# Second attention: exponentials of the first score bank taken head by head by ScalarE, from PSUM

## Chip, cores and metric

The kernel runs on one core of one Trainium2 chip. The metric is device time in microseconds (us) of one execution. TensorE, VectorE, ScalarE, GpSimd and SyncE run programs of their own and meet at semaphores. In the rows PE is TensorE, PEld its weight loads, DVE VectorE, ACT ScalarE, POOL GpSimd and SP SyncE.

## What is computed

A block of a gated model over x, 2 x 1024 tokens of 256 values: an attention onto 64 context rows with a top-32 choice, a quantised feed-forward layer, a second attention onto the same context, and a layer of 8 experts of which each token takes 2. The change lies in the second attention (16 heads of 16 values, 64 keys, mask with one row of keys per token):

```python
def xattn(query, key, value, mask):          # query: normalised x
    q, k, v = proj(query, wq, bq), proj(key, wk, bk), proj(value, wv, bv)
    scores = einsum('bhqd,bhkd->bhqk', q, k) / sqrt(DK)
    scores = where(mask == 0, -inf, scores)
    p = softmax(scores)                      # over 64 keys
    return einsum('bhqk,bhkd->bhqd', p, v) @ wo.T + bo

x = x + tanh(g_xattn[1]) * xattn(layernorm(x), ctx, ctx, mask)
x = x + tanh(g_ffn[1]) * experts(layernorm(x))   # the top 2 of 8 experts for each token
```

## The kernel before, in words

The 2048 tokens are 16 tiles of 128. The second attention is one software-pipelined loop; in pass `it` each engine works on several tiles at once, always in the same order, written out by hand in each engine's program.

TensorE (`stages`, L1035) does in pass `it`: the scores of tile it+1 (`attention_scores`, L978: two mask products and the head products, eight heads of 64 keys into bank 0 and eight into bank 1), the transposes of the probabilities of tile it (`probs_transpose`, L992, eight of 128 x 128), the queries of tile it+2, the expert gate's scores of tile it-3, the output projection of tile it-1 (`project`), the transposes of the second attention's normalised input (x2, tile it+3, L945) and of the experts' input (x3, tile it-2, L954), and the values of tile it. After some passes come the prefix sums of an expert group. Before the loop stand the last products of the feed-forward layer, and the first three passes are mixed with those.

ScalarE (loop at L1276): normalises x3 of tile it-2 (L1285, rows say L1109, the helper), copies the transposed probabilities of tile it out of PSUM (L1292), normalises x2 of tile it+4, copies the queries of tile it+2 with their bias (L1309) and the gate scores (L1313), copies the transposes of x2 (tile it+3, L1322) and of x3 (tile it-2, L1327); the one wait for the x3 transposes stands ahead of the x2 copy, at L1317. Last comes the exponential of tile it+1 (`exponentials`, L1272): one activation over 1024 columns, in place in `EB`.

VectorE (loop at L1816): reciprocal and product that finish the attention output of tile it-1 (L1827, L1828), work of the expert choice in some passes (`choose`, `mark_best`, `sum_choices`, `ranks`, `slots`, `weights`, by groups of tiles), then `masked_scores` of tile it+1 (L1698): the maximum of each head in both banks, negated (`nmax`, L1707), and the scores plus that, written to `EB` in SBUF (L1710, two instructions of 512 columns); then the sum into x (L1848) and its statistics (L1384, L1385).

GpSimd adds an output bias to x (L660), makes the normalisation factor of each x3 tile (L485 to L488) and issues the scatters of the expert table (L672), two for each tile, once VectorE has given the slots of a group. SyncE stores the normalised tokens. The expert stage begins after the last scatter.

Semaphores around the change: `scores1` (scores of a tile are in both banks), `diff1` (both subtractions done: the banks are free for the next tile, and ScalarE may take the exponential), `exp1` (probabilities in `EB`, TensorE may transpose), `p1_tr` (transposes done). `attention_scores` of tile t waits for `diff1` of tile t-1, since both use banks 0 and 1.

Of the kernel before, what the change touches and what calls it, by code (L numbers as in the profile page):

```python
# [5 lines left out]
ALU = mybir.AluOpType  # L6
ACT = mybir.ActivationFunctionType
AX = mybir.AxisListType
# [6 lines left out]
P = 128  # L15
# [11 lines left out]
def flamingo_kernel(nc, x, ctx_in, fside, mask, g_xattn, g_ffn, gamma0, beta0, clip_x, clip_down, w_gate, w_up,  # L27
                    w_down, wq, bq, wk, bk, wv, bv, wo, bo, gate_w, w1, b1, w2, b2, ln_g, ln_b, out):
    B, S, D = x.shape
    S2 = ctx_in.shape[1]  # L30
    I = w_gate.shape[0]
    E, _, F = w1.shape
    NT = B * S // P
# [6 lines left out]
    GT = NT // NG  # L40
# [3 lines left out]
    HC0, HC1 = H0 // DC, H1 // DC  # L44
# [34 lines left out]
    with ExitStack() as stack:  # L79
# [3 lines left out]
        def sem(name):  # L83
            return stack.enter_context(nc.semaphore(name))


        PS = [stack.enter_context(nc.psum_tensor(f"bank{i}", [P, 512], F32)) for i in range(8)]
        X = sb("X", [P, NT, D])
# [4 lines left out]
        EB = EPB[:, 0:2]  # L93
        PB = EPB[:, 2:4]
        xn_t = sb("xn_t", [P, 2, D])
# [46 lines left out]
        nmax = sb("nmax", [P, 2, H1])  # L142
# [182 lines left out]
        rs2_ready = sem("rs2_ready")  # L325
        xn2_ready = sem("xn2_ready")
        x2_tr = sem("x2_tr")
# [2 lines left out]
        q1_ready = sem("q1_ready")  # L330
        scores1 = sem("scores1")
        diff1 = sem("diff1")
        exp1 = sem("exp1")
        p1_tr = sem("p1_tr")
        p1T_ready = sem("p1T_ready")
# [372 lines left out]
        def _(pe):  # L708
# [62 lines left out]
            for it in range(NT + 1):  # L771
                if it + 1 < NT:
                    queries0(it + 1)
                t = it - 1
# [203 lines left out]
            def attention_scores(t):  # L978
                pe.wait_ge(q1_ready, t + 1)
                if t >= 1:  # L980
                    pe.wait_ge(diff1, t)
                for r in range(2):
                    rows = slice(r * RW, (r + 1) * RW)
                    matmul(PS[r][:], maskT[rows, t], keys_id[rows].rearrange("p h k -> p (h k)"), stop=False)
                for c in range(DC):
                    for r in range(2):
                        rows = slice(r * RW, (r + 1) * RW)
                        last = matmul(PS[r][:, c * D:(c + 1) * D], qT[rows, t % 2, c],
                                      K1[rows, t // TB, c, r * D:(r + 1) * D], start=False, stop=(c == DC - 1))
                last.then_inc(scores1, 1)  # L990
# [109 lines left out]
        def _(act):  # L1100
# [7 lines left out]
            def normalise(dst, src, which, t):  # L1108
                return nc.scalar.activation(dst, src, ACT.Identity, scale=rs[:, which, t:t + 1], bias=nb[:, which, t:t + 1])  # L1109
# [160 lines left out]


            def exponentials(t):  # L1272
                act.wait_ge(diff1, t + 1)
                nc.scalar.activation(EB[:, t % 2], EB[:, t % 2], ACT.Exp).then_inc(exp1, 1)

            for it in range(-4, NT + 5):  # L1276
                for g, (t0, t1) in enumerate(GROUPS):
                    if it == t1 + 4:

                        act.wait_ge(dexp_in, g + 1)  # L1280
                        nc.scalar.activation(rt[:, 1, t0:t1], rt[:, 0, t0:t1], ACT.Exp).then_inc(dexp_out, 1)
                t = it - 2
                if 0 <= t < NT:
                    act.wait_ge(rs3_ready, t + 1)
                    normalise(XN[:, t], X[:, t], 4, t).then_inc(xn3_ready, 1)  # L1285
                t = it
                if 0 <= t < NT:
                    act.wait_ge(p1_tr, t + 1)
                    if t >= 2:
                        act.wait_ge(pv1, t - 1)  # L1290
                    for j in range(2):
                        last = nc.scalar.activation(PB[:, t % 2, j * 512:(j + 1) * 512], PS[2 + j][:], ACT.Copy)  # L1292
                    last.then_inc(p1T_ready, 1)
                t = it + 4
                if 0 <= t < NT:
                    act.wait_ge(rs2_ready, t // GT + 1)
                    if t >= 2:
                        act.wait_ge(x2_tr, t - 1)
                    normalise(xn_t[:, t % 2], X[:, t], 3, t).then_inc(xn2_ready, 1)

                tq, tg = it + 2, it - 3
                if 0 <= tg < NT:
                    act.wait_ge(gate_ps, tg + 1)
                if 0 <= tq < NT:
                    act.wait_ge(q1_ps, tq + 1)
                    if tq >= 2:
                        act.wait_ge(scores1, tq - 1)
                    for c in range(DC):
                        last = nc.scalar.activation(qT[:, tq % 2, c], PS[5][:, c * P:(c + 1) * P], ACT.Identity,  # L1309
                                                    scale=float(DH1) ** -0.5, bias=bq4[:, c:c + 1])  # L1310
                    last.then_inc(q1_ready, 1)
                if 0 <= tg < NT:
                    nc.scalar.activation(gs[:, 0, tg], PS[5][:, D:D + E], ACT.Copy).then_inc(gate_ready, 1)  # L1313

                t2, t3 = it + 3, it - 2
                if 0 <= t3 < NT:
                    act.wait_ge(x3_tr, t3 + 1)  # L1317
                if 0 <= t2 < NT:
                    act.wait_ge(x2_tr, t2 + 1)
                    if t2 >= 2:  # L1320
                        act.wait_ge(q1_ps, t2 - 1)
                    nc.scalar.activation(xT[:, t2 % 2].rearrange("p c n -> p (c n)"), PS[4][:, 0:D],  # L1322
                                         ACT.Copy).then_inc(x2T_ready, 1)
                if 0 <= t3 < NT:
                    if t3 >= 2:
                        act.wait_ge(gate_ps, t3 - 1)
                    nc.scalar.activation(x3T[:, t3 % 2].rearrange("p c n -> p (c n)"), PS[4][:, D:2 * D],  # L1327
                                         ACT.Copy).then_inc(x3T_ready, 1)
                if 0 <= it + 1 < NT:
                    exponentials(it + 1)  # L1330
# [43 lines left out]
        def _(dve):  # L1374
# [3 lines left out]
            def link(ins):  # L1378
                n_step[0] += 1
                ins.then_inc(dve_step, 1)  # L1380
                dve.wait_ge(dve_step, n_step[0])
# [316 lines left out]
            def masked_scores(t):  # L1698

                u = t % 2  # L1700
                dve.wait_ge(scores1, t + 1)
                if t >= 2:
                    dve.wait_ge(p1_tr, t - 1)
                E3 = EB[:, u].rearrange("p (r h k) -> p r h k", r=2, h=HC1)
                S3 = [PS[r][:].rearrange("p (h k) -> p h k", h=HC1) for r in range(2)]
                for r in range(2):
                    last = V.tensor_reduce(nmax[:, u, r * HC1:(r + 1) * HC1], S3[r], AX.X, ALU.max, negate=True)  # L1707
                link(last)
                for r in range(2):
                    last = V.tensor_tensor(E3[:, r], S3[r],  # L1710
                                           nmax[:, u, r * HC1:(r + 1) * HC1].unsqueeze(2).to_broadcast([P, HC1, S2]),
                                           ALU.add)
                last.then_inc(diff1, 1)

            dve.wait_ge(prefilled, 16 * 3)
            for k in ROUND_VECTOR:
# [235 lines left out]
```

## Time and profile before

| what | us |
|---|---|
| median of 3 runs (577.45 to 581.29) | 579.56 |
| profiled execution, its own time | 580.11 |
| its span from first to last instruction | 578.0 |
| VectorE busy | 441.9 (76%) |
| TensorE busy, matmuls | 446.4 (77%) |
| ScalarE busy | 347.1 (60%) |
| GpSimd busy | 335.7 (58%) |

The profile is that of one execution. A busy time is the sum of an engine's instructions; a share of the span is a mean over stages that are limited by different engines. Times in rows count from the start of the span. Matmul ends are modelled, so the start of an instruction is the safer end of a row.

### The profile page before, as it was taken

The numbers are of one execution on the slowest core, as the hardware profiler recorded it, in microseconds if no ns is written. First come the engines' busy times: TensorE is split into PE (matmuls) and PEld (weight loads), VectorE is DVE, ScalarE is ACT, GpSimd is POOL, SyncE is SP. The second block draws the span as 40 slices with busy tenths as digits, with TensorE's granted clock in tenths as the row PEclk, the third lists the DMA queues.
The fourth block names the chain that finished last, engine by engine and source line by source line (L and its number), as shares of the span: only waits on it lengthen the run. The fifth ranks groups of instructions, "written<-read, shape, count | busy, mean of one in ns | idle before, by whom it ended". The sixth has DMA issues, their size and how long they took to land.

```text
span 578.0 us, 11713 instructions
## 1 busy us (share of the span) xinstructions
PE 446.4 (77%) x3070; PEld 352.2 (61%) x3073; DVE 441.9 (76%) x2041; ACT 347.1 (60%) x927; POOL 335.7 (58%) x574
## 2 busy tenths in 40 slices
PE   3657695787785788679997987629999999999900
PEld 2445474565564333357886866514999999999900
DVE  6999999999993479867999999870356565666626
ACT  3564897676666598715776654221677777777600
POOL 7467767867865143554331455474377777777630
PEclk9985577555565799977999899657999999999965
DMA  9950200100000000009920000001122222222139
GB/s 240 260 113 19 60 20 21 36 19 19 2 1 2 0 1 1 1 16 359 381 93 20 21 20 21 19 12 28 39 69 73 74 75 73 74 66 71 55 121 346
DMA packets 49807, 42.51 MB, mean 74 GB/s; under 512 B 29288, under 2 KB 43280, under 8 KB 49360
## 3 DMA queue, kind: packets, MB, share of 16 engines
q1 hardware_dynamic: 44256, 29.40, 17.3%
q0 software_dynamic: 4768, 10.28, 5.7%
q10 hardware_dynamic: 720, 2.10, 0.9%
q8 instruction: 26, 0.43, 0.3%
q14 instruction: 37, 0.30, 0.2%
HBM read 32.07 MB, written 9.70 MB: 72 GB/s over the span
## 4 chain that ended last, share of the span: by engine, by line
DVE 59%; PE 12%; issue 9%; POOL 8%; ACT 5%; DVEq 3%; DMA 3%; SPq 0%; POOLq 0%; ACTq 0%
PE bank L710 11%; DVE R L1424 7%; DVE EPB L1430 6%; DVE oT L1827 5%; POOL rsx L695 4%; DVE wT L1902 3%; DVE nmax L1707 3%; DVE o_t L1891 3%; DVE st L1915 2%; DVEq L1889 2%; DVE EPB L1710 2%; DVE tmp L1910 2%; DMA WR<-result 2%; POOL rsx L694 2%; DVE EPB L1413 1%
## 5 line engine op out<-in xcount | busy, mean ns | idle before, releaser
L710 PEld LDWEIGHTS bank<-xT,EPB 128*128 128x128 f32 x624 | 75.6, 192 | 3.5 <-issue 1.6
L710 PE MATMUL bank<-xT,EPB 128*128 128x128 f32 x624 | 76.1, 275 | 1.1 <-ACT xT L1358 1.1
L710 PE MATMUL bank<-R,K 128*128 x312 | 73.6, 379 | 0.0
L485 POOL TENSOR_SCALAR rs<-mv 128x1 f32<-128x1 f32 (+1 forms) x68 | 16.3, 239 | 78.4 <-DVE mv L1385 32.7
L710 PEld LDWEIGHTS bank<-R,K 128*128 128x128 f32 x312 | 56.3, 190 | 6.1
L1902 DVE SCALAR_TENSOR_TENSOR wT<-tmp,mvx,R 128x256 f32<-128x256 f32 x39 | 19.7, 504 | 43.5 <-POOL rsx L695 43.5
L1424 DVE MAX8 R<-EPB 128x8 f32<-128x32 f32 x512 | 52.4, 175 | 0.1
L703 POOL DMA_INDIRECT wT<-tokens,tab x39 | 41.4, 1062 | 15.5 <-DMA tab<-slot_table 8.1
L688 POOL DMA_INDIRECT result<-wT,tab x39 | 40.0, 1025 | 12.1 <-issue 10.6
L710 PE MATMUL bank<-K,xT 128*128 128x256 f32 x64 | 31.3, 640 | 20.3 <-ACT xT L1135 20.3
L1355 ACT ACTIVATE EPB<-WR 128x1024 f32 x39 | 42.1, 1078 | 6.3 <-DVE tile_r L1879 6.1
L1346 ACT ACTIVATE K<-bank,b1T 128x128 f32<-128x128 f32 x156 | 44.3, 372 | 1.1 <-PE bank L710 1.1
L486 POOL TENSOR_TENSOR rs<-rs,minus_half 128x1 f32<-128x1 f32 (+1 forms) x68 | 41.6, 611 | 5.7
L710 PE MATMUL bank<-V,EPB 128*128 128x66 f32 x128 | 28.5, 395 | 19.2 <-ACT EPB L1165 19.2
L1358 ACT ACTIVATE xT<-bank 128x256 f32<-128x256 f32 x39 | 15.0, 384 | 47.1 <-PE bank L1068 47.1
L1430 DVE MATCH_REPLACE8 EPB<-R,EPB 128x32 f32<-128x32 f32 x256 | 41.7, 175 | 0.0
L710 PEld LDWEIGHTS bank<-V,EPB 128*128 128x128 f32 x128 | 25.7, 298 | 24.6 <-ACT EPB L1165 24.6
L1180 ACT ACTIVATE EPB<-bank,nmax 128x64 f32<-128x64 f32 x128 | 38.1, 322 | 3.9 <-DVE nmax L1457 3.9
L1109 ACT ACTIVATE XN<-X,nb,rs 128x256 f32<-128x256 f32 x32 | 19.0, 595 | 30.8 <-POOL nb L488 30.8
L672 POOL DMA_INDIRECT slot_table<-pair,slot x32 | 31.5, 983 | 9.5 <-issue 8.9
L710 PEld LDWEIGHTS bank<-K,xT 128*128 128x128 f32 x64 | 17.8, 306 | 28.9 <-ACT xT L1135 26.3
L710 PE MATMUL bank<-ones_b,ident_b 128*128 128x512 bf16 x87 | 24.7, 449 | 11.2 <-DVE tile_r L1879 5.7
(270 smaller groups left out, 1280.8 us busy)
## 6 DMA issues: line engine op xcount, KB each, us to landing
WR<-in_fside_Bx8xSxS_dram SPq DMA_DIRECT2D x16, 256.0 KB, 3.2
WR<-in_L_ffn_w_dram SPq DMA_DIRECT2D x2, 2048.0 KB, 12.1
R<-in_L_ffn_w_dram SPq DMA_DIRECT2D x2, 2048.0 KB, 21.4
X<-in_x_dram SPq DMA_DIRECT2D x4, 512.0 KB, 5.5
tokens<-XN SPq DMA_DIRECT2D x16, 128.0 KB
WR<-result SPq DMA_DIRECT2D x3, 512.0 KB, 7.1
WR<-result ACTq DMA_DIRECT2D x3, 512.0 KB, 7.5
out_dram<-X SPq DMA_DIRECT2D x3, 512.0 KB, 6.3
```

Source lines behind the costliest of these rows:

```text
L486: link(nc.gpsimd.tensor_tensor(r, r, minus_half[:, 0:t1 - t0], ALU.pow))
L672: nc.gpsimd.indirect_dma_start(out=table[:, :], out_offset=bass.IndirectOffsetOnAxis(ap=slot[:, k, t:t + 1], axis=0), in_=pair[:, k, t], i ...
L688: nc.gpsimd.indirect_dma_start(out=y_d[:, :], out_offset=result(k), in_=y_t[:, k % NY], in_offset=None).then_inc(y_stored[k % NY], 16)
L703: nc.gpsimd.indirect_dma_start(out=xt[:, k % NXT], out_offset=None, in_=xn_d[:, :], in_offset=token(k)).then_inc(ld_xt[k % NXT], 16)
L710: return nc.tensor.matmul(out, lhsT, rhs, start=start, stop=stop)
L1180: last = nc.scalar.activation(e0[:, u, h * S2:(h + 1) * S2], PS[u][:, h * S2:(h + 1) * S2], ACT.Exp, bias=nmax[:, u, h:h + 1], accum_out=s ...
L1346: last = nc.scalar.activation(hT[:, k % 2, c * P:(c + 1) * P], PS[1 + k % 2][:, c * P:(c + 1) * P], ACT.Gelu, bias=b1T[:, bass.ds(e, 1), c])
L1355: nc.scalar.activation(w1c[:, k % 2], w1s[:, bass.ds(e, 1)].rearrange("p a c f -> p (a c) f"), ACT.Copy).then_inc(w1c_ready, 1)
L1424: last = V.max(tops[:, a, h, 8 * r:8 * r + 8], halves[:, t % 2, a, h])
L1430: last = V.match_replace(halves[:, t % 2, a, h], tops[:, a, h, 0:8], halves[:, t % 2, a, h], LOWEST)
L1827: link(V.reciprocal(out, PS[6][:, D:2 * D]))
L1902: link(V.scalar_tensor_tensor(y_t[:, j % NY], tmp[:, v], mvx[:, v, 0:1], flat(lgs[:, bass.ds(e, 1)]), ALU.subtract, ALU.mult))
```

## The change

Of the two score banks of a tile, the second is treated as before: VectorE takes the maximum, subtracts, and ScalarE takes the exponential in `EB` (now 512 columns in one activation). For the first bank VectorE only takes the maximum and posts it (`nmax1`); ScalarE then takes the exponential of each of the eight heads from PSUM, with the head's negated maximum as the activation's bias, 64 columns each, and posts `half_exp1` after the eighth. TensorE's scores of the next tile wait for `half_exp1` as well as for `diff1`. On ScalarE the normalisation of x2 moves ahead of the copies of the transposed probabilities. Line numbers behind the change are shifted by up to some 10.

```diff
             def attention_scores(t):
                 pe.wait_ge(q1_ready, t + 1)
                 if t >= 1:
+                    pe.wait_ge(half_exp1, t)
                     pe.wait_ge(diff1, t)
...
             def exponentials(t):
+                u = t % 2
+                act.wait_ge(nmax1, t + 1)
+                for h in range(HC1):
+                    last = nc.scalar.activation(EB[:, u, h * S2:(h + 1) * S2], PS[0][:, h * S2:(h + 1) * S2], ACT.Exp,
+                                                bias=nmax[:, u, h:h + 1])
+                last.then_inc(half_exp1, 1)
                 act.wait_ge(diff1, t + 1)
-                nc.scalar.activation(EB[:, t % 2], EB[:, t % 2], ACT.Exp).then_inc(exp1, 1)
+                nc.scalar.activation(EB[:, u, 512:1024], EB[:, u, 512:1024], ACT.Exp).then_inc(exp1, 1)
...
+                t = it + 4
+                if 0 <= t < NT:
+                    act.wait_ge(rs2_ready, t // GT + 1)
+                    if t >= 2:
+                        act.wait_ge(x2_tr, t - 1)
+                    normalise(xn_t[:, t % 2], X[:, t], 3, t).then_inc(xn2_ready, 1)
                 t = it
                 if 0 <= t < NT:
                     act.wait_ge(p1_tr, t + 1)
...
-                t = it + 4
-                if 0 <= t < NT:
-                    act.wait_ge(rs2_ready, t // GT + 1)
-                    if t >= 2:
-                        act.wait_ge(x2_tr, t - 1)
-                    normalise(xn_t[:, t % 2], X[:, t], 3, t).then_inc(xn2_ready, 1)
...
-                E3 = EB[:, u].rearrange("p (r h k) -> p r h k", r=2, h=HC1)
                 S3 = [PS[r][:].rearrange("p (h k) -> p h k", h=HC1) for r in range(2)]
-                for r in range(2):
-                    last = V.tensor_reduce(nmax[:, u, r * HC1:(r + 1) * HC1], S3[r], AX.X, ALU.max, negate=True)
-                link(last)
-                for r in range(2):
-                    last = V.tensor_tensor(E3[:, r], S3[r],
-                                           nmax[:, u, r * HC1:(r + 1) * HC1].unsqueeze(2).to_broadcast([P, HC1, S2]),
-                                           ALU.add)
-                last.then_inc(diff1, 1)
+                V.tensor_reduce(nmax[:, u, 0:HC1], S3[0], AX.X, ALU.max, negate=True).then_inc(nmax1, 1)
+                link(V.tensor_reduce(nmax[:, u, HC1:2 * HC1], S3[1], AX.X, ALU.max, negate=True))
+                V.tensor_tensor(EB[:, u, 512:1024].rearrange("p (h k) -> p h k", h=HC1), S3[1],
+                                nmax[:, u, HC1:2 * HC1].unsqueeze(2).to_broadcast([P, HC1, S2]),
+                                ALU.add).then_inc(diff1, 1)
```

ScalarE in one full pass of the loop, before (`EPB` holds both `EB` and the copied transposes, `K` is the x3T copy's memory, `gT` the gate scores'):

```order
L1109 ACTIVATE XN<-X,nb,rs 128x256 [waits rs3_ready]
L1292 ACTIVATE EPB<-bank 128x512 [waits pv1,p1_tr]
L1292 ACTIVATE EPB<-bank 128x512
L1109 ACTIVATE xn_t<-X,nb,rs 128x256 [waits x2_tr,rs2_ready]
L1309 ACTIVATE qT<-bank,bq 128x128 [waits scores1,q1_ps,gate_ps]
L1309 ACTIVATE qT<-bank,bq 128x128
L1313 ACTIVATE gT<-bank 128x8
L1322 ACTIVATE xT<-bank 128x256 [waits q1_ps,x2_tr,x3_tr]
L1327 ACTIVATE K<-bank 128x256 [waits gate_ps]
L1274 ACTIVATE EPB<-EPB 128x1024 [waits diff1]
```

and the same pass with the change:

```order
L1112 ACTIVATE XN<-X,nb,rs 128x256 [waits rs3_ready]
L1112 ACTIVATE xn_t<-X,nb,rs 128x256 [waits x2_tr,rs2_ready]
L1307 ACTIVATE EPB<-bank 128x512 [waits pv1,p1_tr]
L1307 ACTIVATE EPB<-bank 128x512
L1318 ACTIVATE qT<-bank,bq 128x128 [waits scores1,q1_ps,gate_ps]
L1318 ACTIVATE qT<-bank,bq 128x128
L1322 ACTIVATE gT<-bank 128x8
L1331 ACTIVATE xT<-bank 128x256 [waits q1_ps,x2_tr,x3_tr]
L1336 ACTIVATE K<-bank 128x256 [waits gate_ps]
L1279 ACTIVATE EPB<-bank,nmax 128x64 [waits nmax1]
L1279 ACTIVATE EPB<-bank,nmax 128x64 x7
L1283 ACTIVATE EPB<-EPB 128x512 [waits diff1]
```

The x2 normalisation (`xn_t`) has moved up by two places, and nine activations stand where one stood, behind the same two copies.

TensorE at the start of a pass, before (mask products, scores, then the transposes of the probabilities):

```order
L710 MATMUL bank<-ctx_d,mask_i 128x512 [waits diff1,q1_ready]
L710 MATMUL bank<-ctx_d,mask_i 128x512
L710 MATMUL bank<-K,qT 128x256 x4
L997 MATMUL bank<-ident,EPB 128x128 [waits p1T_ready,exp1]
L997 MATMUL bank<-ident,EPB 128x128 x7
```

and with the change:

```order
L712 MATMUL bank<-ctx_d,mask_i 128x512 [waits diff1,half_exp1,q1_ready]
L712 MATMUL bank<-ctx_d,mask_i 128x512
L712 MATMUL bank<-K,qT 128x256 x4
L1000 MATMUL bank<-ident,EPB 128x128 [waits p1T_ready,exp1]
L1000 MATMUL bank<-ident,EPB 128x128 x7
```

No matmul has moved; the first of the pass waits for `half_exp1` too.

## Rows read from the trace of the kernel before

**Rows 1.** Stretches: length, busy PE, PEld, DVE, ACT, POOL; granted clock, DMA share, GB/s

```profile
280.00:304.00 24.00, 24.00 (x286) 20.19 (x285) 23.45 (x37) 17.11 (x41) 8.11 (x19) 1.00 0.55 207
...
318.00:322.00 4.00, 4.00 (x22) 3.05 (x23) 3.62 (x10) 0.61 (x2) 1.04 (x3) 0.57 0.10 33
...
332.00:340.00 8.00, 5.79 (x68) 4.45 (x64) 7.64 (x31) 3.29 (x11) 6.61 (x10) 1.00 0.07 17
```

**Rows 2.** Timeline, TensorE, one pass: start, duration, engine, line, operation, tiles, count

```profile
285.96 1.09 PE L997 MATMUL bank<-ident,EPB 128*128 128x128 f32 x8
...
287.79 0.51 PE L710 MATMUL bank<-gw,K 128*128 128x8 f32 x4
288.15 1.11 PE L710 MATMUL bank<-wT,oT 128*128 128x256 f32 x4
289.10 0.38 PE L945 MATMUL bank<-ident,xn_t 128*128 128x128 f32 x2
289.32 0.38 PE L954 MATMUL bank<-ident,XN 128*128 128x128 f32 x2
...
290.64 0.39 PE L710 MATMUL bank<-ctx_d,mask_i 64*128 64x512 bf16 x2
...
291.83 1.09 PE L997 MATMUL bank<-ident,EPB 128*128 128x128 f32 x8
```

**Rows 3.** Timeline, ScalarE, the same pass; in brackets idle time and its releaser

```profile
289.74 0.38 ACT L1322 ACTIVATE xT<-bank 128x256 f32<-128x256 f32 x1 [0.19 <-PE bank L954]
290.02 0.38 ACT L1327 ACTIVATE K<-bank 128x256 f32<-128x256 f32 x1
290.28 1.06 ACT L1274 ACTIVATE EPB<-EPB 128x1024 f32<-128x1024 f32 x1
```

**Rows 4.** Timeline, VectorE, one pass

```profile
291.16 1.74 DVE L1827 RECIPROCAL oT<-bank 128x256 f32<-128x256 f32 x1
...
294.58 1.29 DVE L1710 TENSOR_TENSOR EPB<-bank,nmax 128x512 f32<-128x512 f32 x2
295.79 0.47 DVE L1848 SCALAR_TENSOR_TENSOR X<-bank,vfac,X 128x256 f32<-128x256 f32 x1
...
296.86 1.74 DVE L1827 RECIPROCAL oT<-bank 128x256 f32<-128x256 f32 x1
```

**Rows 5.** Timeline, ScalarE: activations of the expert stage, exponentials of the first attention

```profile
450.10 1.14 ACT L1346 ACTIVATE K<-bank,b1T 128x128 f32<-128x128 f32 x4
451.10 1.08 ACT L1355 ACTIVATE EPB<-WR 128x1024 f32 x1
...
63.67 0.32 ACT L1180 ACTIVATE EPB<-bank,nmax 128x64 f32<-128x64 f32 x1 [0.51 <-DVE nmax L1457]
63.89 0.19 ACT L1180 ACTIVATION_READ_ACCUMULATOR EPB<-bank,nmax 128x1 f32 x1
63.98 0.31 ACT L1180 ACTIVATE EPB<-bank,nmax 128x64 f32<-128x64 f32 x1
```

**Rows 6.** Timeline: exponential of tile 1, transposes of tiles 1 and 14

```profile
267.87 1.06 ACT L1274 ACTIVATE EPB<-EPB 128x1024 f32<-128x1024 f32 x1
...
269.40 1.09 PE L997 MATMUL bank<-ident,EPB 128*128 128x128 f32 x8
...
354.10 1.09 PE L997 MATMUL bank<-ident,EPB 128*128 128x128 f32 x8
```

**Rows 7.** Timeline: best marks, reciprocal of tile 13, third group's first scatter, last scatter

```profile
353.75 0.14 DVE L1757 COPY gT<-gT 128x3 f32<-128x3 f32 x1
...
355.01 1.76 DVE L1827 RECIPROCAL oT<-bank 128x256 f32<-128x256 f32 x1
...
370.10 1.09 POOL L672 DMA_INDIRECT slot_table<-pair,slot  x1 [0.16 <-issue]
...
393.01 0.96 POOL L672 DMA_INDIRECT slot_table<-pair,slot  x1 [0.30 <-issue]
```

**Rows 8.** Timeline, TensorE, after its longest pause inside the loop

```profile
317.97 0.21 PE L710 MATMUL bank<-mb,upper_b 128*128 128x32 bf16 x1 [2.71 <-DVE mv L1385]
```

More of the change, by code:

```diff
@@ L332, in flamingo_kernel @@
         diff1 = sem("diff1")
+        nmax1 = sem("nmax1")
+        half_exp1 = sem("half_exp1")
         exp1 = sem("exp1")
```

## Prediction

> **What bounds the kernel now.** I read the page's slices first. The second attention runs from about 258 us to 394 us, and there VectorE is full in nearly every slice while TensorE is full only in the first half. Then the busy times by stretch: in 24 us of the loop's even part TensorE shows 24.00 and VectorE 23.45, ScalarE 17.11 [rows 1]. So two engines are tight together and ScalarE has slack on paper. A busy sum does not say who waits, so the timelines come next, one engine at a time, over one pass of the loop.
>
> TensorE [rows 2]: tile 4's probability transposes start at 285.96 and tile 5's at 291.83, 5.87 us apart. In between stand queries, gate scores (287.79), the output projection (288.15), the transposes of x2 (289.10) and of x3 (289.32), the values, and the scores of the next tile but one (290.64). It never pauses. VectorE [rows 4]: reciprocal to reciprocal 291.16 to 296.86, 5.70 us, also without a pause. Later passes are longer, because the expert choice lands on VectorE: from tile 1's transposes (269.40) to tile 14's (354.10) are 13 passes in 84.70 us, 6.52 each [rows 6].
>
> ScalarE [rows 3] hides the point that decides. It copies x2T at 289.74, 0.04 after the x3 transposes end on TensorE (289.32 + 0.38), then x3T at 290.02, then starts the exponentials of tile 5 at 290.28. So those exponentials start 290.28 - 285.96 = 4.32 us after tile 4's transposes, and cannot start sooner, because the copy ahead of them waits for TensorE's work in the same pass. Today that is harmless: the next scores (290.64) wait for VectorE's subtraction only, and the 1.06 us exponential runs beside the values and the scores.
>
> **The change, part by part.**
>
> VectorE loses one of two subtractions per tile: two take 1.29 [rows 4], so 0.64 each, 16 times, 10.3 us of VectorE work. What is late next decides if that is worth anything.
>
> ScalarE exchanges one 1.06 us exponential for eight of 64 columns out of PSUM and one of 512. Nothing in this stage shows the new form. The rows that bound it: behind four activations of 128 columns with a bias pointer the next instruction starts 1.00 after the first of them (450.10 to 451.10), one every 0.25 [rows 5]. Columns cost (1.06 - 0.38) / (1024 - 256) = 0.0009 us each [rows 3], so 64 fewer make that 0.19. The first attention's own exponentials, 64 columns with a maximum as bias and an accumulator, start every 0.31 (63.67 to 63.98), split at 63.89 by the accumulator's read, 0.22 and 0.09 [rows 5]. So the interval lies between 0.09 (the least seen between two such instructions) and 0.31; I take 0.20, between the 0.19 and the 0.22 of the two nearest rows. The eighth lasts 0.32. Eight are done after 7 x 0.20 + 0.32 = 1.72 us.
>
> The Trainium skill (ScalarE: Activation LUTs, section "What ACT_TABLE_LOAD costs") gives an activation with a bias pointer 280 ns plus 0.833 ns a column, and lets neighbours overlap by 93 ns. By that page 128 columns would start every 0.294 where the trace has 0.25, and 64 every 0.240; taken at its word the total below would be some 4 us higher, an estimate from that page.
>
> TensorE gains a wait: the scores of the next tile wait for the eight exponentials of this one, since they overwrite the same bank. Queued behind the scores on TensorE is the whole pass: transposes, queries, gate, projection, x2, x3, values; and ScalarE's next copies wait for the x2 and x3 transposes. That closes a loop. From one tile's transposes: 4.32 to the start of the exponentials [rows 2, 3], 1.72 for eight, 0.05 to reach TensorE (as the 0.04 the other way), 1.19 for the scores (290.64 to 291.83) until the next transposes. Sum 7.28 us a pass. TensorE's own work ends at 290.64 - 285.96 = 4.68 and the bank is free at 6.09, so TensorE idles 1.41 us a pass.
>
> The second exponential (512 columns, about 0.6 by the same column cost) ends 0.6 after the eight; the transposes that need it start 1.24 after them. Cost nothing, hidden by the scores. VectorE's first maximum is on hand some 0.65 us after the scores (put as long as a subtraction of the same columns), the exponentials start 4.3 us after: cover 3.6 us, so the new wait for the maximum costs nothing, and neither do the longest VectorE passes, which lose 0.64 and drop near 7.3.
>
> The normalisation of x2 moves ahead of the copies of the transposed probabilities. Between the end of an exponential (290.28 + 1.06 = 291.34) and of the transposes that read it (291.83 + 1.09 = 292.92) ScalarE has 1.58 us in which those copies cannot start [rows 2, 3]; one normalisation already stood there, and a second fits, put at 0.5 from the 0.38 of a copy of as many columns. GpSimd's bias add gets its input sooner. Value 0, except in the first pass, up to 0.5.
>
> Now the sum. First pass: tile 1's exponentials start at 267.87 [rows 6]; by the new order its successor's scores start at 267.87 + 1.72 + 0.05 and tile 1's transposes at 270.83, 1.43 later than 269.40, less up to 0.5 for the moved normalisation; I take +1.2. Then 13 passes. The pass after tile 1 has no gate scores (0.36), no x3 transposes (0.22) and no x3T copy (0.26): 6.44. The next lacks the gate: 6.92. Ten full ones: 72.8. The last lacks the x2 transposes and copy (0.22 and 0.28): 6.78. Together 92.94 against 84.70, so +8.24. Tile 14's transposes come 9.4 us late, at 363.5.
>
> The tail gives some back. VectorE's pass for tile 13 began at 355.01 because VectorE was behind; now it comes after the projection of tile 12: tile 13's transposes at 356.7, projection ends 2.19 + 1.11 later, at 360.0, addition and statistics 1.07 (295.79 to 296.86) [rows 4], best marks 1.26 (353.75 to 355.01) [rows 7], so 362.4. From there to the third group's first scatter were 15.09 us (355.01 to 370.10), less one subtraction 0.64: 376.85, against 370.10. From 370.10 to 393.97 GpSimd issues 18 scatters and one normalisation factor without a pause, and the expert stage follows them [rows 7]; the shift passes through whole. So +6.8. The profiled execution took 580.11 us (578.0 of span and 2.1 around it), 0.55 over the median of 579.56; I forecast 580.11 + 6.8 = 586.9, say 587.0.
>
> **Rivals.** A difference of 1%, 5.8 us, is about what a measurement of this kernel tells from none.
>
> First, VectorE goes on setting the pace and the 0.64 comes off each pass: 15 passes, 9.6 us, 570.5. For it: VectorE has no gap in 24 us [rows 4]. It decides if the eight exponentials are read out by the time TensorE finishes the values, 4.68 after the transposes; with a start at 4.32 that leaves 0.36 us for 1.72 of work. Against it stands that start, tied to TensorE. Chance 0.10.
>
> Second, the interval is shorter: at the 0.09 floor eight take 0.95, a pass 6.51, and 13 passes give back 10.0: 576.9; midway, at 0.145, 5.0, 581.9. Against it: both near rows. Chance 0.12.
>
> Third, the interval of the accumulator's rows, 0.31: eight take 2.49, 0.77 more a pass, 10.0 over 13 passes, 596.9. An interval over 0.25, which gives 591.5, has a chance of 0.10; an accumulator's read, which the new exponentials lack, speaks against it.
>
> Fourth, the clock. The granted clock was 0.57 between 318 and 322, 1.2 GHz for most of it, after TensorE had idled 2.71 us before 317.97 [rows 1, 8]; yet from 332 to 340, TensorE busy 5.79 of 8.00, it stayed at 1.00, 2.4 GHz [rows 1]. The new loop idles 1.41 of 7.28, a larger busy share than that. If it fell to that mean, the 4.9 us that TensorE's steps take of the loop would last up to 1 / 0.57 as long, 3.7 us more a pass; in half of 13 passes 24 us, 611. Chance 0.06.
>
> **How the numbers follow.** My own case, 0.62, spans 583 to 592. Range: the second rival's end, 577, to the third's, 597; left out are the first rival and the fourth, 0.16. Slower by over 1% (above 585.4): 0.53 of my 0.62, and the third and fourth, 0.69. Faster by over 1% (below 573.8): the first, 0.10. Within: the second and the rest of mine, 0.21.
>
> **What would show it.** Right: in the even part tile-to-tile distance of the transposes 7.2 to 7.4; TensorE idle about 1.4 before each scores, released by ScalarE's eighth small exponential; VectorE with idle time before its first maximum or its reciprocal; eight exponentials in about 1.7; granted clock 1.00 there. Wrong: transposes 6 us apart or less, VectorE still without a gap, or the scores released by the subtraction.

## The result, and the profile after

The changed kernel takes 589.08 us (median, 587.78 to 591.92) against 579.3 (577.45 to 581.29) for the kernel before, measured beside it: ratio 1.0182, 95% interval 1.0143 to 1.022. It is slower by 1.8%, some 9.8 us where 7 were forecast, and inside the range. The profiled execution took 589.54, with a span of 587.4.

Stretch of the even part, changed kernel (length, busy PE, PEld, DVE, ACT, POOL; granted clock, DMA share, GB/s), to hold against the first of [rows 1]:

```profile
280.00:304.00 24.00, 19.73 (x246) 16.67 (x248) 16.87 (x28) 18.04 (x60) 5.32 (x12) 1.00 0.58 215
```

TensorE goes from 24.00 busy to 19.73 and VectorE from 23.45 to 16.87, in the same 24 us, at the full clock. ScalarE, which received the work, is at 18.04 and far from full. All engines have slack now, and a stage in which nobody is full is one in which engines wait for each other in turn. Where they wait is read from one pass, an engine at a time. TensorE, as [rows 2]:

```profile
292.20 1.09 PE L1000 MATMUL bank<-ident,EPB 128*128 128x128 f32 x8
...
295.55 0.38 PE L956 MATMUL bank<-ident,XN 128*128 128x128 f32 x2
...
296.54 0.40 PE L712 MATMUL bank<-EPB,head_ones 128*32 128x128 f32 x8
298.37 0.39 PE L712 MATMUL bank<-ctx_d,mask_i 64*128 64x512 bf16 x2 [1.42 <-issue]
...
299.56 1.09 PE L1000 MATMUL bank<-ident,EPB 128*128 128x128 f32 x8
```

ScalarE in the same pass, as [rows 3]:

```profile
295.97 0.38 ACT L1331 ACTIVATE xT<-bank 128x256 f32<-128x256 f32 x1 [0.71 <-PE bank L956]
296.25 0.38 ACT L1336 ACTIVATE K<-bank 128x256 f32<-128x256 f32 x1
296.52 1.75 ACT L1279 ACTIVATE EPB<-bank,nmax 128x64 f32<-128x64 f32 x8
298.09 0.70 ACT L1283 ACTIVATE EPB<-EPB 128x512 f32<-128x512 f32 x1
```

VectorE, as [rows 4]:

```profile
297.01 1.76 DVE L1832 RECIPROCAL oT<-bank 128x256 f32<-128x256 f32 x1 [0.31 <-PE bank L712]
...
299.66 0.69 DVE L1714 TENSOR_REDUCE nmax<-bank 128x8 f32<-128x512 f32 x1 [0.43 <-PE bank L712]
...
302.89 0.48 DVE L1853 SCALAR_TENSOR_TENSOR X<-bank,vfac,X 128x256 f32<-128x256 f32 x1 [1.22 <-PE bank L712]
```

The loop can be walked in these rows. TensorE transposes the probabilities at 292.20 and works its way to the x3 transposes, whose end at 295.93 lets ScalarE copy (295.97, after 0.71 of waiting for just this). The eight exponentials start behind both copies, at 296.52, which is 4.32 after 292.20, and end at 298.27. TensorE, done with the values since 296.94, starts the next scores at 298.37, and 1.19 later the next transposes: 7.36 from start to start, where it was 5.87. The row puts the 1.42 us pause down to "issue"; that it was the eighth exponential that was waited for is read from the start times, and from the first pass, where the same wait carries its name (261.72 below). VectorE, almost without a gap before, now waits for TensorE three times in the pass.

The transposes of the other tiles and the marks of the tail, of the changed kernel, as [rows 6, 7], with VectorE's first maximum, the scores of tile 1 and the transposes of tile 0 ahead of them:

```profile
259.18 0.66 DVE L1714 TENSOR_REDUCE nmax<-bank 128x8 f32<-128x512 f32 x1
...
261.72 0.61 PE L712 MATMUL bank<-ctx_d,mask_i 64*128 64x512 bf16 x2 [3.33 <-ACT EPB L1279]
...
263.97 1.97 PE L1000 MATMUL bank<-ident,EPB 128*128 128x128 f32 x8
...
268.46 1.76 ACT L1279 ACTIVATE EPB<-bank,nmax 128x64 f32<-128x64 f32 x8
...
271.51 1.10 PE L1000 MATMUL bank<-ident,EPB 128*128 128x128 f32 x8
...
359.45 1.09 PE L1000 MATMUL bank<-ident,EPB 128*128 128x128 f32 x8
...
365.17 1.76 DVE L1832 RECIPROCAL oT<-bank 128x256 f32<-128x256 f32 x1
...
366.32 1.09 PE L1000 MATMUL bank<-ident,EPB 128*128 128x128 f32 x8
...
379.63 1.09 POOL L674 DMA_INDIRECT slot_table<-pair,slot  x1 [0.16 <-issue]
...
402.52 0.95 POOL L674 DMA_INDIRECT slot_table<-pair,slot  x1 [0.30 <-issue]
```

Tile 1 to tile 14 is 94.81 us, against 84.70 ([rows 6]). The last scatter comes at 402.52 against 393.01 ([rows 7]), 9.51 later, and the span is longer by 9.4: what the loop loses passes through to the end whole. In the kernel before, the same three instructions at the start of the loop:

```profile
258.53 1.25 DVE L1707 TENSOR_REDUCE nmax<-bank 128x8 f32<-128x512 f32 x2
...
261.25 0.61 PE L710 MATMUL bank<-ctx_d,mask_i 64*128 64x512 bf16 x2 [3.52 <-DVE EPB L1710]
...
263.50 1.97 PE L997 MATMUL bank<-ident,EPB 128*128 128x128 f32 x8
```

TensorE waits ahead of tile 1's scores in both kernels, 3.52 us for VectorE's subtraction before and 3.33 for the eight exponentials now.

Of the thirteen passes between the transposes of tiles 1 and 14 twelve are what the loop makes them, also those in which VectorE works on the expert choice. One is not: tile 11 to tile 12 takes 8.41. GpSimd, ScalarE and TensorE around it:

```profile
342.36 0.96 POOL L674 DMA_INDIRECT slot_table<-pair,slot  x1 [0.30 <-issue]
343.34 0.73 POOL L662 TENSOR_TENSOR X<-X,bo_bc 128x256 f32<-128x256 f32 x1
...
345.23 0.27 POOL L490 TENSOR_SCALAR nb<-mv,rs 128x1 f32<-128x1 f32 x1
...
345.54 0.60 ACT L1112 ACTIVATE XN<-X,nb,rs 128x256 f32<-128x256 f32 x1 [2.52 <-issue]
...
343.69 1.09 PE L1000 MATMUL bank<-ident,EPB 128*128 128x128 f32 x8
...
352.10 1.09 PE L1000 MATMUL bank<-ident,EPB 128*128 128x128 f32 x8
```

GpSimd issued six scatters in a row from 335.74; the one at 342.36 is the sixth. Only then it made the normalisation factor of an x3 tile, done at 345.50, and ScalarE's normalisation at 345.54 had waited 2.52 us with everything else of the pass behind it.

### The profile page after: what moved, and what is told of

It is laid out like the page before. It is cut to its first block, busy times and chain, and to the rows that moved or that the text cites. A ratio compares the mean times of both kernels' runs of the same rounds, so it can differ in the third digit from the quotient of the medians.

```text
span 587.4 us, 11828 instructions
## 1 busy us (share of the span) xinstructions
PE 441.2 (75%) x3073; PEld 349.5 (59%) x3073; DVE 435.0 (74%) x2025; ACT 366.6 (62%) x1055; POOL 334.8 (57%) x574
## 4 chain that ended last, share of the span: by engine, by line
DVE 41%; PE 22%; issue 11%; POOL 9%; ACT 5%; DMA 4%; SPq 4%; DVEq 3%; POOLq 0%; ACTq 0%
PE bank L712 17%; DVE R L1433 5%; DVE EPB L1439 5%; POOL rsx L697 4%; DVE wT L1907 3%; DVE o_t L1896 3%; PE bank L1000 2%; DVE st L1920 2%; DVEq L1894 2%; DMA WR<-result 2%; DVE tmp L1915 2%; POOL rsx L696 2%; POOL slot_table L674 1%; DVE mvx L1921 1%; DMA b1n<-in_L_ffn_b_dram 1%
## 5 line engine op out<-in xcount | busy, mean ns | idle before, releaser
L1832 DVE RECIPROCAL oT<-bank 128x256 f32<-128x256 f32 x16 | 28.1, 1757 | 4.7 <-PE bank L712 4.4
```

Source lines behind the costliest of these rows:

```text
L1832: link(V.reciprocal(out, PS[6][:, D:2 * D]))
```

## The experiments

All kernels compute the whole function. The theories that the expectations speak of: L, the loop just walked sets the pass, because the exponentials stand behind copies that wait for TensorE's work of the same pass. Its rivals: M, the moved normalisation of x2 costs something; S, ScalarE simply has too much to do; O, the order of ScalarE's work alone makes the difference, whatever the exponentials are; V, VectorE is still the engine that counts; C, TensorE's pauses lower its clock and that makes the passes long. G is about the slow pass: GpSimd's run of six scatters makes it. A pass is the distance from one tile's probability transposes to the next one's; "even passes" are those of tiles 4 to 8. Between kernels the start of the whole loop differs by some us as well (tile 0's transposes stood between 258.3 and 265.7 in these traces), so passes are the sharper measure. The table has all of it; each ratio is against the kernel before as it was measured beside that kernel (its medians lay between 579.3 and 580.75). Tile 0 to 15 is from one execution of each.

| kernel | even pass | tile 0 to 15 | median, us | ratio (95%) |
|---|---|---|---|---|
| before | 5.87 | 98.5 | 579.3 | |
| after | 7.36 | 107.6 | 589.08 | 1.0182 (1.0143 to 1.022) |
| e1_order_back | 7.36 | 106.6 | 587.09 | 1.015 (1.0109 to 1.0192) |
| e3_exp_first | 5.99 | 99.8 | 579.05 | 0.9999 (0.997 to 1.0029) |
| e5_four_heads | 6.53 | 100.9 | 581.97 | 1.0047 (1.0015 to 1.0079) |
| e6_sixteen_heads | 10.5 to 11.1 | 153.3 | 634.0 | 1.0949 (1.0912 to 1.0985) |
| e2_before_moved_norm | 5.86 | 98.0 | 580.33 | 1.0005 (0.9982 to 1.0029) |
| e4_before_exp_first | 5.86 | 98.4 | 578.52 | 0.9974 (0.9947 to 1.0001) |
| e9_spread_scatters | 7.36 | 106.4 | 587.04 | 1.012 (1.0079 to 1.016) |
| e10_bank_max | 5.86 | 90.5 | 568.4 | 0.9809 (0.9767 to 0.9851) |
| e7_bank_max_old_place | 6.92 | 102.6 | 580.02 | 1.0025 (0.9991 to 1.0059) |
| e11_exp_first_spread | 5.98 | 97.1 | 576.93 | 0.9949 (0.992 to 0.9977) |
| e12_before_spread | 5.86 | 99.8 | 580.49 | 0.9999 (0.9977 to 1.0022) |

**The normalisation put back** (e1_order_back). The change without its move of the x2 normalisation:

```diff
-                t = it + 4
...
-                    normalise(xn_t[:, t % 2], X[:, t], 3, t).then_inc(xn2_ready, 1)
                 t = it
                 if 0 <= t < NT:
                     act.wait_ge(p1_tr, t + 1)
...
+                t = it + 4
...
+                    normalise(xn_t[:, t % 2], X[:, t], 3, t).then_inc(xn2_ready, 1)
```

> The changed kernel, with the normalisation of x2 put back behind the copies of the transposed probabilities on ScalarE. Theory L (a loop between TensorE and ScalarE sets the pass: x3 transposes, copies, eight exponentials, scores, transposes): the move costs nothing and saves nothing in a full pass, because ScalarE waits for the x3 transposes later in the same pass anyway; passes stay at 7.36 us, the time within 2 us of 589.1. Rival M (the moved normalisation delays the copies and is what made the kernel slower): passes fall back towards 6.5 us and the time to about 580.

The even passes stay at 7.36, so the move costs nothing there, and M falls as the cause. The one slow pass is another matter: it takes 7.60 here (340.83 to 348.43), where the change has 8.41. In both it waits for GpSimd's factor. In the change the x3 normalisation starts 1.85 after the transposes and the copy of x2T 2.96 behind it; here it is 1.48 and 2.51, together 0.8. So the move has a part of at most 0.8 in one pass; how much of that is its own was not taken further.

**The exponentials ahead of the copies** (e3_exp_first). The change, with one block moved:

```diff
+                if 0 <= it + 1 < NT:
+                    exponentials(it + 1)
                 t2, t3 = it + 3, it - 2
...
-                if 0 <= it + 1 < NT:
-                    exponentials(it + 1)
```

> The changed kernel, with the exponentials of the next tile moved ahead of the x2T and x3T copies on ScalarE, so that they no longer wait for the x3 transposes; the work of every engine is the same. Theory L: the exponentials start about 2.95 us after the transposes of the probabilities instead of 4.32, the first bank is free at about 4.7, as TensorE finishes the values, and full passes take about 5.9 to 6.0 us where VectorE's expert choice does not make them longer; the time falls by 11 to 18 us to 571 to 578. Rival S (ScalarE simply has too much to do, since its work per pass grew by 1 us): no ScalarE work is taken away, so passes stay near 7.3 and the time near 589.

Same instructions on the same engine, another place in its queue. TensorE, ScalarE and TensorE in an even pass, then ScalarE and TensorE in the longest:

```profile
289.52 1.09 PE L1000 MATMUL bank<-ident,EPB 128*128 128x128 f32 x8
...
292.46 1.76 ACT L1279 ACTIVATE EPB<-bank,nmax 128x64 f32<-128x64 f32 x8
...
294.33 0.39 PE L712 MATMUL bank<-ctx_d,mask_i 64*128 64x512 bf16 x2
...
338.64 0.60 ACT L1112 ACTIVATE XN<-X,nb,rs 128x256 f32<-128x256 f32 x1 [4.89 <-POOL nb L490]
...
345.27 1.97 PE L1000 MATMUL bank<-ident,EPB 128*128 128x128 f32 x8
```

The exponentials start 2.94 after the transposes (289.52) instead of 4.32, the pause ahead of the scores is all but gone, and an even pass takes 5.99. That is still the loop: the eighth exponential ends at 294.22, 0.11 before the scores, and 2.94 + 1.76 + 0.11 + 1.18 = 5.99, now only 0.12 above the 5.87 of TensorE's own work. S falls: ScalarE does all of that work in 5.99 us a pass. The time, 579.05, missed the 571 to 578 that L expected. The reason stands in the other two rows: two passes around the expert choice stayed long, 7.91 and 11.40 us, the longer one behind GpSimd's six scatters, for which ScalarE waits 4.89 us. After that the eight transposes took 1.97 instead of 1.09, the lower of the two clock levels.

**Order alone, in the kernel before** (e4_before_exp_first, e2_before_moved_norm). In one kernel the block of the last diff is moved, in the other the x2 normalisation, as the change moves it; nothing else is changed:

> The kernel before, with its one exponential per tile moved ahead of the x2T and x3T copies, as a control to the run that did this to the changed kernel. Theory L: the exponential waits for VectorE's subtraction, which in the even passes ends about as late as the copies do today, and the next scores do not wait for the exponential; nothing is gained, and the copies behind it come later: between 579 and 584. Rival O (the order of ScalarE's program is by itself worth 10 us, whatever the exponentials): the time falls to about 570.

> The kernel before, with only the normalisation of x2 moved ahead of the copies of the transposed probabilities. Theory L: no part of the loss; TensorE and VectorE stay full, the even passes at 5.7 to 5.9 us, the time within 3 us of 579.9 (a later copy could cost about 0.5 us in a pass in which GpSimd's scatters make the x3 normalisation late). Rival M (the moved normalisation costs most of it): the time rises by 5 us or more, to 585 or over.

Even passes of 5.86 in both, and times that can't be told from before (the first lies a little under what was expected for it). So O falls: ScalarE's order is worth 1.4 us a pass only when TensorE's next scores wait for ScalarE's read-out of the bank, that is, only with this change.

**Four heads, sixteen heads** (e5_four_heads, e6_sixteen_heads). In one kernel four heads go to ScalarE and VectorE subtracts the other twelve:

```diff
-                for h in range(HC1):
+                for h in range(HC1 // 2):
...
-                nc.scalar.activation(EB[:, u, 512:1024], EB[:, u, 512:1024], ACT.Exp).then_inc(exp1, 1)
+                nc.scalar.activation(EB[:, u, 256:1024], EB[:, u, 256:1024], ACT.Exp).then_inc(exp1, 1)
...
```

> The changed kernel, with only four heads of the first bank taken by ScalarE from PSUM; VectorE subtracts for the other four before it posts the maximum, and the second exponential takes 768 columns. Theory L: four activations fewer on the loop, 4 x 0.196 = 0.78 us, so full passes of 6.55 to 6.6 us; about 11 passes gain up to that, the time falls by 6 to 9 us to 580 to 583. Rival C (a lower TensorE clock caused by TensorE's pauses of 1.4 us makes the passes long): pauses shrink to 0.6 us, granted clock and single steps of TensorE would have to change; by theory L they stay at 1.00 and 1.09 us for eight transposes.

ScalarE and TensorE in an even pass of it:

```profile
291.95 0.93 ACT L1279 ACTIVATE EPB<-bank,nmax 128x64 f32<-128x64 f32 x4
...
292.98 0.39 PE L712 MATMUL bank<-ctx_d,mask_i 64*128 64x512 bf16 x2 [0.60 <-issue]
```

Four exponentials less take 0.82 off the read-out (1.75 to 0.93), and the pass falls from 7.36 to 6.53: microsecond for microsecond, while VectorE has more to do. That is L, and the opposite of V. C falls too: between 280 and 304 the granted clock is 1.00 and eight transposes take 1.09, here as in the change. In the other kernel a second loop of eight takes the other bank as well, so that VectorE subtracts nothing, and TensorE's next scores wait for the sixteenth:

```diff
...
+                for h in range(HC1):
+                    last = nc.scalar.activation(EB[:, u, 512 + h * S2:512 + (h + 1) * S2], PS[1][:, h * S2:(h + 1) * S2],
+                                                ACT.Exp, bias=nmax[:, u, HC1 + h:HC1 + h + 1])
+                last.then_inc(exp1, 1)
...
```

> The changed kernel, with both banks taken head by head by ScalarE: sixteen activations of 64 columns, no subtraction on VectorE, scores of the next tile wait for the sixteenth. Theory L: eight more on the loop, 8 x 0.196 = 1.57 us, full passes of 8.9 us, the time up by 15 to 20 us to 604 to 609, though VectorE loses another 0.6 us of work per tile. Rival V (VectorE's work sets the pace, and the changed kernel is slow for another reason): the time falls, by up to 9 us, to about 580.

TensorE and ScalarE over one pass of it, then a stretch:

```profile
303.10 0.39 PE L712 MATMUL bank<-ctx_d,mask_i 64*128 64x512 bf16 x2 [3.10 <-ACT EPB L1282]
...
304.46 1.97 PE L999 MATMUL bank<-ident,EPB 128*128 128x128 f32 x8
306.23 1.65 PE L712 MATMUL bank<-xT,wT 128*128 128x128 f32 x8
...
310.20 1.75 ACT L1278 ACTIVATE EPB<-bank,nmax 128x64 f32<-128x64 f32 x8
311.77 1.81 ACT L1282 ACTIVATE EPB<-bank,nmax 128x64 f32<-128x64 f32 x8
...
313.94 1.60 PE L712 MATMUL bank<-K,qT 64*128 64x256 f32 x8
```

```profile
300.00:320.00 20.00, 13.80 (x109) 11.86 (x108) 8.16 (x12) 12.38 (x47) 3.38 (x8) 0.83 0.05 15
```

The direction is L's, and here the wait carries its name. The size was missed, 634 where 604 to 609 was expected: sixteen exponentials explain a pass of 8.9, and it took 11.0. The rest is the clock. After a pause of 3.10 us TensorE runs its next block slowly: in the pass from 304.46 the transposes take 1.97, the queries 1.65 and the next scores 1.60, where the change has 1.09, 1.06 and 1.04. That is 2.0 us, at a mean granted clock of 0.83, and the loop passes it on because it waits for TensorE. It comes back in every pass, in part or in full: the eight transposes take 1.38 to 1.97 from tile 0 to tile 14.

**GpSimd's scatters, one tile a pass** (e9_spread_scatters, e12_before_spread, e11_exp_first_spread). The change, with the scatters of the first two expert groups issued one tile (two scatters) a pass instead of three tiles (six):

```diff
-                    if it == RANK_AT[GROUP_OF[t]] + (t - t0) // 3:
+                    if it == RANK_AT[GROUP_OF[t]] + (t - t0) // (1 if t0 < 7 else 3):
```

> The changed kernel, with the scatters of the first two expert groups issued for one tile in each pass instead of three. Theory G (the one pass of 8.41 us, after tile 11's transposes, comes from GpSimd's run of six scatters, which holds up the normalisation factor of an x3 tile, behind which ScalarE's whole pass waits): that pass falls to 7.4, the other passes stay at 7.36, the time falls by 1 us, to about 588. Rival: the long pass comes from VectorE's expert choice; then it stays at 8.4.

TensorE, tiles 11 and 12:

```profile
341.46 1.09 PE L1000 MATMUL bank<-ident,EPB 128*128 128x128 f32 x8
...
348.82 1.09 PE L1000 MATMUL bank<-ident,EPB 128*128 128x128 f32 x8
```

The pass of 8.41 is gone: transposes at 334.10, 341.46, 348.82, 356.17. So the run of six is a cause of that pass. The same line in the kernel before, and in the kernel with the exponentials ahead of the copies:

> The kernel before, with only the scatters of the first two groups spread. Theory G: its pass of 8.95 us (from 332.59 to 341.54) falls by 1.5 to 2.5 us, the time to 577 to 579, if VectorE does not take the room; in the rival case nothing changes beyond 1 us.

> The changed kernel, with the exponentials ahead of the copies and the scatters of the first two groups spread over the passes. In the run with the exponentials ahead alone, one pass of 11.4 us and one of 7.9 stood beside even ones of 5.99. Theory G (GpSimd's run of six scatters holds up an x3 normalisation, ScalarE's pass waits behind it): the 11.4 falls to 7 or less and the time by 4 us, to 574 to 576. Rival: VectorE's expert choice makes that pass long; then the time stays at 579.

In the kernel before, ScalarE's wait for GpSimd's factor shrinks from 4.46 to 1.04 us, and yet that pass grows from 8.95 to 9.93 (334.53 to 344.46) and the time stays (ratio 0.9999): G falls there. With the exponentials first, that pass goes from 11.40 to 8.99, not to 7 or less as expected, and the time to 576.93, above the 574 to 576 expected. What is late next, in the latter kernel (VectorE's maximum, then the statistics of an x3 tile):

```profile
333.79 1.74 ACT L1279 ACTIVATE EPB<-bank,nmax 128x64 f32<-128x64 f32 x8 [2.08 <-DVE nmax L1714]
...
336.20 0.19 PE L712 MATMUL bank<-mb,upper_b 128*128 128x24 bf16 x1 [2.50 <-DVE mv L1394]
```

and in the kernel before with the same line:

```profile
342.88 0.19 PE L710 MATMUL bank<-mb,upper_b 128*128 128x24 bf16 x1 [2.88 <-DVE mv L1385]
```

In both, TensorE holds the prefix sums of an expert group until VectorE, busy with the choice, has delivered. The run of scatters was only one of two things that end there, and taking it away uncovers the other: a step of mine that failed. The kernels with four heads and with one maximum in the old place (below), whose scatters are the change's, have a long pass at the same tile too, 9.88 and 8.96; these were not taken apart.

**One maximum for a bank** (e7_bank_max_old_place, e10_bank_max). Since the softmax of a head is the same for any number subtracted from all its scores, one maximum for each bank can stand for eight heads' maxima. (In exact arithmetic; a head whose scores all lie far below the bank's maximum would lose precision.) Then each bank is one maximum, one exponential out of PSUM, and no subtraction, and TensorE's next scores wait for both banks' exponentials:

```diff
...
+                for r in range(2):
+                    act.wait_ge(nmax1, 2 * t + r + 1)
+                    last = nc.scalar.activation(EB[:, u, r * 512:(r + 1) * 512], PS[r][:], ACT.Exp,
+                                                bias=nmax[:, u, r:r + 1])
+                last.then_inc(exp1, 1)
...
+                for r in range(2):
+                    V.tensor_reduce(nmax[:, u, r:r + 1], PS[r][:], AX.X, ALU.max, negate=True).then_inc(nmax1, 1)
...
```

One kernel has this alone, the exponentials in the place that the change gives them; the other has the exponentials ahead of the copies and the scatters spread as well:

> The changed kernel, with one maximum for each bank and one activation of 512 columns from each bank, no subtraction, the exponentials in the place that they have in the changed kernel (behind the x2T and x3T copies), scatters as they were. Theory L: the loop is 4.32 to the start of the exponentials, 1.2 for two activations, 0.05, 1.19 for the scores: full passes of 6.75 us, so 0.6 a pass less than the changed kernel, the time 578 to 583. If only the work of VectorE counted, which here is 1.3 us per tile less than before, passes would fall to 5.9 and the time to about 569.

> A version made from the findings: one maximum for each bank of eight heads in place of one for each head (the softmax is the same by the subtraction of any number per row and head), so that ScalarE takes each bank with one activation of 512 columns out of PSUM and VectorE subtracts nothing; exponentials ahead of the x2T and x3T copies; scatters of the first two groups spread as in the run beside this one. Theory L: both banks are read 2.95 + 0.7 + 0.5 = 4.2 us after the transposes, before TensorE ends the values at 4.7, so TensorE's own 5.87 us set the pass; VectorE needs 4.5 us and the expert choice fits beside it; 13 passes of 5.9 in place of 6.5 give 8 us: 568 to 573. Rival V (VectorE's choice passes or GpSimd's scatters still make passes of 7 us): 575 to 580.

ScalarE and TensorE in the first of the two:

```profile
295.83 1.27 ACT L1278 ACTIVATE EPB<-bank,nmax 128x512 f32<-128x512 f32 x2
...
297.24 0.39 PE L712 MATMUL bank<-ctx_d,mask_i 64*128 64x512 bf16 x2 [0.99 <-ACT EPB L1278]
```

Against the kernel before, VectorE has both subtractions less, 1.29 us a tile, yet the pass is 6.92, over a microsecond longer, because the read-out still stands behind the copies. The sum for it was 6.75; the two activations took 1.27 in place of 1.2 and the hand-over 0.14 in place of 0.05. The second kernel, stretch and pass:

```profile
270.00:305.00 35.00, 35.00 (x422) 29.38 (x418) 27.91 (x63) 27.26 (x66) 11.02 (x26) 1.00 0.61 216
```

```profile
287.68 1.09 PE L999 MATMUL bank<-ident,EPB 128*128 128x128 f32 x8
...
290.63 1.28 ACT L1278 ACTIVATE EPB<-bank,nmax 128x512 f32<-128x512 f32 x2
...
292.36 0.39 PE L712 MATMUL bank<-ctx_d,mask_i 64*128 64x512 bf16 x2
```

TensorE is busy for 35.00 of 35.00 us, as it was before (34.98), and VectorE now has slack (27.91, where it had 34.10). An even pass stays at 5.86; what gains are the passes with the expert choice, of which the two longest are down to 7.16 and 7.77, from 10.97 and 8.95 before. Tile 0 to tile 15 takes 90.5 us instead of 98.5, and the kernel is the fastest of the table: 568.4, ratio 0.9809. With the same order and the same scatters, but a maximum for each head, it was 97.1 (e11_exp_first_spread), so most of the 7.9 us came with the one maximum; in the old place it gave 102.6, so it takes the order as well. That its loop also began earlier (258.59 against 263.50) was not taken apart.

## Why the prediction was right, and where it was off

- **The loop.** Right in kind. The exponentials start 4.32 after the transposes, as forecast, and TensorE's pause is 1.42 where 1.41 was worked out. An even pass is 7.36 for 7.28. The interval between exponentials is (298.09 - 296.52) / 8 = 0.196, for 0.20. The first exponential starts as forecast; 0.05 of the 0.08 lies in the hand-over, as the scores start 0.10 behind the end of the eighth, and 0.03 in that end, 1.75 rather than 1.72. (The last one is longer than the 0.32 that was taken for it, 1.75 - 7 x 0.196 = 0.38, more than the shorter interval gives back.) Moving the exponentials ahead of the copies, or taking four of them away, shortened the pass by what the loop gives for it: that part is shown, not argued.
- **The Trainium skill's figure.** By the figures of the Trainium skill (ScalarE: Activation LUTs, section "What ACT_TABLE_LOAD costs") one of them would start every 0.240 us, which would make a pass of 7.56, an estimate from that page. The trace has 0.196 and 7.36, and the measurement decides. A total by 0.240 would have been nearer to 589 only by luck, because other terms were short.
- **The first pass, mis-sized.** Forecast +1.2 for tile 1's transposes, measured 271.51 - 269.40 = 2.11. Of the 0.91 between them 0.47 stands already in tile 0's transposes (263.97 for 263.50). Tile 1's scores do wait for tile 0's eight exponentials, a pass sooner than the prediction counted, but that is not what makes the 0.47: from VectorE's first maximum to these scores it was 261.25 - 258.53 = 2.72 us before and is 261.72 - 259.18 = 2.54 now. VectorE came to that maximum 0.65 later; why stays open, as the starts of the loop differ by microseconds from kernel to kernel. Of the rest, 0.23 had been taken off for the moved normalisation, and was not seen; 0.12 more passed from tile 0's transposes to tile 1's exponentials, and 0.09 from there to tile 1's transposes.
- **The slow pass, valued at nothing.** The prediction checked the longest passes for VectorE's work only, and gave GpSimd's run of six scatters no term, though it stood in the trace of the kernel before too (from 327.29, with ScalarE's x3 normalisation at 337.02 waiting 4.46 us behind it). That pass is 8.41 - 7.28 = 1.13 over the forecast; 1.05 of it goes when the scatters are spread (7.36). The moved normalisation, valued at 0 too, has a part of up to 0.8 in the same pass (7.60 with it put back).
- **The sum.** Up to tile 13's transposes these errors make 0.9 (first pass), 1.1 (slow pass) and 9 x 0.08 = 0.7, so 2.7: forecast 356.7, measured 359.45. From there the tail came as forecast: reciprocal of tile 13 to the third group's first scatter 379.63 - 365.17 = 14.46, for 14.45; the expert stage is unchanged. The whole miss, 379.63 for 376.85, is the 2.7 of the loop.
- **The rivals.** VectorE does not set the pace: it waits for TensorE in the loop, and giving it back four heads took the ratio from 1.0182 to 1.0047. The interval was near the 0.20 taken, and neither 0.09 nor 0.31. The clock stayed at 1.00 from 280 to 304, so the fourth rival did not come about at pauses of 1.42 us; with pauses of 3.10 us, in the kernel with sixteen heads, the clock did fall.
- **What the change was worth with its loop almost out of the way.** The prediction's first rival would have given 570.5. With the exponentials ahead of the copies the loop costs only 0.12 us a pass, VectorE is spared as much, and the time is 579.05, ratio 0.9999. In the even part TensorE had no gap before either (24.00 of 24.00, [rows 1]), so nothing VectorE gives up there can shorten a pass: it stayed at 5.86 even with both subtractions gone (e10_bank_max).

## What to carry to other kernels

When work moves from an engine that posts "buffer free" to another one, price its place in that engine's queue first and its duration second: here the same nine activations cost 1.5 us a pass or 0.1, by standing behind or ahead of two copies that wait for the engine that waits for them. Walk such a loop from the waiting instruction back to itself and sum it; busy shares show only that nobody is full. And before giving an engine relief, look for a second one without a gap beside it, and for what ends the long passes: in two of the three kernels in which the scatters were spread, that uncovered VectorE's share in the same pass.

## What was not expected of the hardware

- Pauses of 1.42 us in every 7.36 left the granted clock of TensorE at 1.00 throughout 280 to 304. Pauses of 3.10 us in passes of 10.5 to 11.1 brought it to a mean of 0.83, with eight transposes at 1.38 to 1.97 instead of 1.09 us after them. So in the pass shown the second eight activations cost about 2 us beyond their own time.
- Activations of 64 columns out of PSUM with a pointer as bias started every 0.196 us, without an accumulator. Two of 512 columns took 1.28 together, between four of the 64 (0.93) and eight (1.75), so one bias for a whole bank is the cheaper form where the arithmetic allows it.
